# Two-layer graph attention: the transposed softmax factors copied by ScalarE instead of VectorE, and the residual and mask loads issued behind the q and key loads

## The edit

`inv_t` is copied out of PSUM by ScalarE at the head of step `h == 1`, ahead of that step's group copies, instead of by VectorE at the same step behind its first group copy; the waits of the copy and its semaphore stay. On SyncE the load of `x1` moves from the front of a tile's issues to behind the four q loads (and key loads), and the load of the mask for two tiles ahead moves from ahead of the last q load to behind them all.

```diff
                     if not (static(i) and i < LAG):
                         store(i - LAG, (p - LAG) % 2)
-                    load_x1(i, p)
                     for h in range(HEADS):
-                        if h == HEADS - 1 and not (static(i) and i >= TILES - 2):
-                            load_mask(i + 2, p)
                         if not (static(i) and i == TILES - 1):
                             load_q(i + 1, h)
                         if load_after:
                             load_keys(b + 1, h)
+                    load_x1(i, p)
+                    if not (static(i) and i >= TILES - 2):
+                        load_mask(i + 2, p)
                     if first_of and not (static(b) and b == 0):
                         load_v(b)
...
+                def copy_inv(i):                              # ScalarE
+                    act.wait_ge(wide_turned, i + 1)
+                    if not (static(i) and i == 0):
+                        act.wait_ge(o_done, i)
+                    nc.scalar.activation(inv_t[:], misc[:, 0:P], ACT.Copy).then_inc(inv_t_done, 1)
+
                 def step(i, p):
                     for h in range(HEADS):
                         mine = [g for g in range(GROUPS) if COPIES[h][g] == "A"]
+                        if h == 1 and not (static(i) and i == 0):
+                            copy_inv(i - 1)
                         copy_blocks(i, p, h, mine[0])
...
                 step(TILES - 1, 1)
+                copy_inv(TILES - 1)
...
-                def copy_inv(i):                              # VectorE
-
-                    dve.wait_ge(wide_turned, i + 1)
-                    if not (static(i) and i == 0):
-                        dve.wait_ge(o_done, i)
-                    nc.vector.tensor_copy(inv_t[:], misc[:, 0:P]).then_inc(inv_t_done, 1)
...
-                        if h == 1 and not (static(i) and i == 0):
-                            copy_inv(i - 1)
...
-                copy_inv(TILES - 1)
```

## What the kernel has to compute

```python
mask = jnp.where(adj[0] == 0, jnp.float32(NEG), jnp.float32(0.0))
qkv = x @ in_proj_w.T + in_proj_b
q, k, v = jnp.split(qkv, 3, axis=-1)          # heads: (B, H=4, N=2048, D=32)
scores = jnp.einsum('bhnd,bhmd->bhnm', q, k) / jnp.sqrt(jnp.float32(D))
scores = scores + mask[None, None]
attn = jax.nn.softmax(scores, axis=-1)
out = jnp.einsum('bhnm,bhmd->bhnd', attn, v)
out = out.transpose(0, 2, 1, 3).reshape(B, N, E)
return out @ out_w.T + out_b
# x = layernorm(x + the above)
```

## Where the time went without the edit

| what | value |
|---|---|
| time, median of 3 runs | 3305.3 us (3304.56 to 3306.49) |
| profiled execution: its own time, its span | 3306.49 us, 3304.6 us |
| TensorE matmul, weight load | busy 97%, 83% of the span |
| VectorE, ScalarE | busy 84%, 81% |
| ScalarE exponential, 128x2048 (L1829) | 512 times, mean 2001 ns |
| ScalarE copy of a group, 128x512 from PSUM (L1834) | 1536 times, mean 591 ns |
| SyncE load of a mask tile (L1635) | 512 KB, 3.4 us to landing |
| SyncE load of keys (L1629) | 256 KB each, 96 of them, 5.3 us to landing |

### Its profile

How to read it: one execution, slowest core, us unless ns; L and a number is a source line. 1 busy time by engine, 2 the same in 40 slices (tenths; PEclk the granted TensorE clock), 3 DMA queues, 4 the chain that set the end, 5 groups by cost and what they waited for, 6 DMA issues and landing times.

```text
span 3304.6 us, 110099 instructions
## 1 busy us (share of the span) xinstructions
PE 3205.9 (97%) x35734; PEld 2739.1 (83%) x35734; DVE 2759.5 (84%) x6309; ACT 2687.0 (81%) x3724; POOL 668.9 (20%) x1547
## 2 busy tenths in 40 slices
PE   5999999999999978999999999999999999999999
PEld 4889999999899967888887887887887887887887
DVE  6877777777777748998998998998998998998997
ACT  4667777777777748898898998998998988998897
POOL 2544444444444430000000000000000000000000
PEclk9999999999999989999999999999999999999999
DMA  6988888988889744114114114114114114114111
GB/s 221 294 259 266 238 263 248 267 258 244 256 237 271 237 132 99 59 52 103 54 53 103 59 52 103 54 53 103 59 52 103 54 53 103 59 52 99 57 53 36
DMA packets 506580, 447.28 MB, mean 135 GB/s; under 512 B 52848, under 2 KB 462960, under 8 KB 490096
## 3 DMA queue, kind: packets, MB, share of 16 engines
q1 hardware_dynamic: 506480, 446.25, 46.5%
HBM read 325.72 MB, written 120.32 MB: 135 GB/s over the span
## 4 chain that ended last, share of the span: by engine, by line
PE 57%; DMA 2%; SPq 2%; issue 1%; DVE 0%; ACT 0%; POOLq 0%; POOL 0%; DVEq 0%
PE l_blocks_ L1753 27%; PE l_av_ L1769 14%; PE l_scores_ L1737 14%; DMA l_keys_<-kept_stacks 2%; PE l_misc_ L1784 2%; SPq L1622 1%; SPq L1629 1%; PE l_misc_ L1778 0%; DVE l_t_ L1868 0%; SPq L1635 0%; DMA l_q_<-kept_stacks 0%; SPq L1653 0%; ACT l_t_ L1829 0%; SPq L1645 0%; SPq L1657 0%
## 5 line engine op out<-in xcount | busy, mean ns | idle before, releaser
L1868 DVE CUSTOM_DVE_ANT_0 l_t_<-l_scores_,l_mask_ 128x1024 f32<-128x1024 f32 x1024 | 1222.2, 1214 | 53.6 <-DMA l_mask_<-kept_mask 19.6
L1753 PE MATMUL l_blocks_<-c_ident,l_t_ 128*128 128x128 f32 x8192 | 1171.9, 275 | 3.0 <-ACT l_pt_ L1834 2.9
L1753 PEld LDWEIGHTS l_blocks_<-c_ident,l_t_ 128*128 128x128 f32 x8192 | 917.5, 140 | 263.6 <-ACT l_pt_ L1834 175.1
L1829 ACT ACTIVATE l_t_<-l_t_,l_neg_max_ 128x2048 f32<-128x2048 f32 x512 | 1024.3, 2001 | 25.2 <-DVE l_neg_max_ L1874 25.2
L1834 ACT ACTIVATE l_pt_<-l_blocks_ 128x512 f32<-128x512 f32 x1536 | 855.1, 591 | 220.5 <-PE l_blocks_ L1753 220.4
L1737 PE MATMUL l_scores_<-l_keys_,l_q_ 96*128 96x512 f32 x2048 | 732.8, 439 | 36.9 <-DMA l_keys_<-kept_stacks 34.9
L1769 PE MATMUL l_av_<-l_pt_,l_v_ 128*32 128x128 f32 x16384 | 552.9, 276 | 0.0
L507 PE MATMUL l_av_<-l_xv_,l_pt_ 128*128 128x128 f32 x4096 | 521.0, 275 | 0.0
L1879 DVE COPY l_pt_<-l_blocks_ 128x512 f32<-128x512 f32 x512 | 354.2, 692 | 161.7 <-PE l_blocks_ L1753 161.5
L507 PEld LDWEIGHTS l_av_<-l_xv_,l_pt_ 128*128 128x128 f32 x4096 | 488.7, 192 | 0.1
L1769 PEld LDWEIGHTS l_av_<-l_pt_,l_v_ 128*32 128x32 f32 x16384 | 416.1, 109 | 85.8 <-issue 85.7
(11 more groups left out here) (79 smaller groups left out, 2227.5 us busy)
## 6 DMA issues: line engine op xcount, KB each, us to landing
l_adj_<-adj SPq DMA_DIRECT2D x128, 1024.0 KB, 6.0
l_mask_<-kept_mask SPq DMA_DIRECT2D x128, 512.0 KB, 3.4
kept_stacks<-l_qk_ SPq DMA_DIRECT2D x384, 128.0 KB, 3.6
kept_xt<-l_prep_ SPq DMA_DIRECT2D x127, 256.0 KB, 6.2
l_q_<-kept_stacks SPq DMA_DIRECT2D x1536, 16.0 KB, 1.7
l_keys_<-kept_stacks SPq DMA_DIRECT2D x96, 256.0 KB, 5.3
l_q_<-kept_xt SPq DMA_DIRECT2D x128, 128.0 KB, 2.3
kept_x1v<-l_x1v_ SPq DMA_DIRECT2D x128, 128.0 KB, 4.0
```

What stands on the lines that cost most here:

```text
L1753: last = nc.tensor.transpose(blocks[:, (g % 2) * BANK + k * P:(g % 2) * BANK + (k + 1) * P], t[:, h, m * P:(m + 1) * P], c["ident"][:])
L1829: nc.scalar.activation(t[:, h, :], t[:, h, :], ACT.Exp, bias=neg_max[:, h:h + 1], accum_out=row_sum[p][:, h:h + 1]).then_inc(prob_done, 1)
L1868: nc.vector.tensor_tensor_reduce(out=t[:, h, cols], in0=scores[:, cols], in1=mask[p][:, cols], scale=1.0, scalar=-3.0e38, op0=ALU.add, op1 ...
```

## On the chip

Change in run time: +0.88%.

The changed kernel took 3333.8 us (median of four runs, 3330.5 to 3336.5) against 3304.9 us before: a ratio of 1.0088, 95% interval 1.007 to 1.0106. It is 29 us slower, where 3293 us was forecast. The profiled execution took 3332.5 us with a span of 3330.6 us.

A forecast was written before the change was run, and what follows sets the result against it. The prediction took TensorE to bound layer 1. From 3305.3 us it took 14 us for earlier keys at seven changes of graph and added 2 us for leftovers on ScalarE, giving 3293 us, range 3286 to 3305.

The forecast's parts named there:

- x1 and the mask have far more slack in a steady tile than the move costs: Loads in a steady tile: q, x1 and the mask have far more slack than moving them costs.
- what the keys gain when x1 and the mask step aside: Seven changes of graph: last keys land 2 to 3 us earlier, removing about 2.0 of 2.6 us each, 14 us.
- a 128x128 copy hides in ScalarE's 0.41 us of idle time: ScalarE before the group 0 transposes are ready: added copy, estimated 0.24 us, fits in 0.41 us idle; cost 0 us.
- VectorE's relief brings nothing: VectorE loses a 0.28 us copy in each of 128 tiles but only waits longer for TensorE; counted as nothing.
- The way to a slower kernel that the forecast held strongest: ScalarE copy overruns idle time by 0.2 us, delaying TensorE in 128 tiles: +26 us, less 14, 3317 us; slower: chance 0.08.
- 18.4 us of idle time of the weight loads: Waits of the scores' weight loads at the seven changes of graph: 18.4 us in all, taken as 2.6 us a graph.

## Looking back

### Why the prediction was wrong

**Outcome and main cause.** The forecast was 3293 us and the kernel took 3333.8 us, 29 us more than before. The cause is the new place of the x1 load behind the next graph's keys. At each of the seven changes of graph GpSimd gets to start on the x1 tile only 6.1 to 6.8 us after the load's issue. GpSimd works in program order, and its residual, which wants x1, stands ahead of the rstd (the reciprocal standard deviation) of an older tile, which VectorE wants; VectorE stops, its copy of the transposes comes late, and TensorE stands still for 4.1 to 5.3 us, 33.7 us in all. With the x1 load alone put back in front the kernel took 3302.9 us, a ratio of 1.0003 to before. With x1 left late and only GpSimd's two operations swapped it took 3297.6 us. With both loads moved and the copy left on VectorE it took 3332.2 us.

**The step that failed.** The forecast said that x1 and the mask have far more slack in a steady tile than the move costs, which holds: a steady tile took 15.8 us before and after. For the change of graph it then counted only what the keys gain when x1 and the mask step aside, and put at nothing, without a reason, what x1 loses by standing behind them. Two facts were needed, and both were in the code and the profile before. The keys that go ahead of it are 12 loads of 256 KB with a landing of 5.3 us each. And the x1 tile's first reader is not the far-off addition on VectorE but GpSimd's residual, which is ahead of the rstd in GpSimd's loop. The slack of a load has to be taken to the first instruction on any engine that waits for it, not to the use of the result.

On the first fact, the Trainium skill's page "DMA: Bandwidth & Descriptors", section "Two DMAs through the same engine are not ordered", says that within one queue of one DMA engine descriptors start in order. The traces agree: at the changes of graph the 64 KB of x1 landed 6.0 to 6.7 us after their issue behind the keys, and in 1.8 to 2.0 us where they were issued in front of them.

**The copy.** The forecast that a 128x128 copy hides in ScalarE's 0.41 us of idle time, and that VectorE's relief brings nothing, was right: the copy alone gave a ratio of 1.0006 (0.9996 to 1.0015). The copy was estimated at 0.24 us and took 0.28. The way to a slower kernel that the forecast held strongest, a copy that delays TensorE in each tile and costs 26 us, did not occur.

**The keys.** The forecast took 2.0 of 2.6 us at each change of graph for recoverable, 14 us in all. The mechanism is right, as the waits for keys do shrink when the mask steps aside; the term was too large. Its 2.6 us came from 18.4 us of idle time of the weight loads. TensorE's matmuls, which are what counts, waited only 13.4 us for keys, 1.9 us a change, so not even all of it would have made 14 us. In the kernel as changed the waits for keys are gone, but much larger ones came. With x1 in front they went from 13.4 to 3.7 us, and 10.0 us of waits for q took their place, so nothing was gained. Those came from SyncE: at five of the seven changes, where its loop over the graphs jumps back, it issued its next store 6.3 to 6.7 us after the store's data was ready, and the q loads come behind that store. With the loop written out as well, the kernel took 3285.7 us, 0.9952 of before. The loop written out in the kernel before took 3294.2 us, so 6.5 of these 15 us belong to the loop, and the 8.5 us between the two are what moving the mask load, with the copy, brought in place of 14.

That the gap hangs on the loop is shown. The Trainium skill's page "Runtime: NRT & Kernel Launch", section "Instruction fetch mechanics", says that a taken branch whose target is not in the current two pages must fetch the target page by a DMA before the engine goes on. The traces agree as far as they go: the gap is there at jumps back to the loop's head and not in the written-out loop, 20 DMA packets of the kind "instruction" go with the loop (74 against 54), and two of them lie in the 8 us gap looked at, the second behind the load traffic. The trace does not say which engine a packet is for, so that SyncE waits for such a packet is likely and not shown.

**The rest of the loss.** In the two profiled executions layer 1 grew by 32.4 us. TensorE idled 20.0 us more: 33.7 us of new waits, less those for keys and q that went. The other 12.4 us are busy time, for the same 27008 matmuls. The granted clock fits that: it was 0.63 to 0.82 over the 8 us from the end of each stall, and 1.00 behind the waits for keys of the kernel before. The forecast had no term for it. It goes with the stalls, but no run changed the clock alone.

### What to carry to other kernels

When a load moves behind a burst, follow it to every engine that waits for it, and look at what that engine does next in its order: a small helper operation can hold up the whole pipeline, and here swapping two lines on that engine took back the whole loss, as putting the load back did. Price a reordering at the places where traffic is dense and not only in the steady tile, for what it delays as well as for what it lets pass. Take the size of a stall from the engine that sets the time, here the matmuls and not the weight loads. When a wait goes away and the time does not move, list the waits again: here keys turned into q, and the reason lay in a loop on the issuing engine.

### What the runs showed of the hardware that was not expected

- At five jumps back of its outer loop SyncE issued a store 6.3 to 6.7 us after the store's data was ready. In one of these gaps 1.39 MB of loads and two packets of the kind "instruction" went through. With the loop written out the store at that place came 0.03 us after its data.
- Stalls of TensorE of 4.1 to 5.3 us were followed by 8 us at a granted clock of 0.63 to 0.82, at all seven changes of graph. After the waits of 0.9 to 1.7 us for keys in the kernel before, the same 8 us show 1.00.
